# A graph network with experts on one core: residual rows stored to the output tensor, expert results scatter-added onto it, closing copy left out

### Which function is being tuned?

```python
x = x + L0_gnn(layernorm(x), ...)      # relational graph layer
x = x + L0_ffn(layernorm(x), ...)      # the better half of the nodes
x = x + L1_gnn(layernorm(x), ...)      # graph attention
x = x + L1_ffn(layernorm(x), ...)      # the last layer:
    gate_scores = x @ Wg + bg
    _, idx = jax.lax.top_k(gate_scores, K)            # K = 2 of E = 8
    mask = jax.nn.one_hot(idx, E, dtype=x.dtype).sum(axis=-2)
    h = gelu(einsum('td,edh->teh', xf, W1) + b1)      # 256 -> 512
    y = einsum('teh,ehd->ted', h, W2) + b2            # 512 -> 256
    out = einsum('ted,te->td', y, mf)
```

### What does the change do?

Stage 9 stores the residual rows to `out`, and the expert results are scatter-added onto `out`. The table `sums_out` and the two closing copies are gone. `out` is made 256 rows longer, for the spare rows: `NP` becomes the length of `out` and of the padded input `x`, and `NR` takes the old value of `NP` at all other places (tables, index limits), which keep their sizes.

```diff
-NP = NT * P
+NR = NT * P
+NP = NR + 2 * P
...
-    sums_out = dram("sums_out", [NP + 2 * P, D])
...
-                        sp.dma_start(sums_out[2 * q * P:2 * (q + 1) * P, :].rearrange("(j p) d -> p j d", p=P), x3[:, q % 3, :, :]).then_inc(x3_out[q % 3], 16)
+                        sp.dma_start(out[2 * q * P:2 * (q + 1) * P, :].rearrange("(j p) d -> p j d", p=P), x3[:, q % 3, :, :]).then_inc(x3_out[q % 3], 16)
...
-            copied = sem("s11_copied")
...
-            def copy_out(eng, k):
-
-                for b in range(2):
-                    eng.wait_ge(y_out[b], 16 * (TILES // 2))
-                half = slice(k * (NP // 2), (k + 1) * (NP // 2))
-                eng.dma_start(out[half, :].rearrange("(q r) d -> q (r d)", r=16),
-                              sums_out[half, :].rearrange("(q r) d -> q (r d)", r=16)).then_inc(copied, 16)
-                eng.wait_ge(copied, 32)
...
-                    copy_out(sp, 0)
...
-                        pool.indirect_dma_start(out=sums_out[:, :], in_=y[:, s, :], in_offset=None,
+                        pool.indirect_dma_start(out=out[:, :], in_=y[:, s, :], in_offset=None,
                                                 out_offset=bass.IndirectOffsetOnAxis(ap=ids[:, s:s + 1], axis=0),
                                                 compute_op=ALU.add).then_inc(y_out[s % 2], 16)
...
-                    copy_out(act, 1)
```

More of the change, by code:

```diff
@@ L49 @@
 PAIRS = NT // 2
-CAP = NP + 2 * P
+CAP = NR + 2 * P
 TILES = 2 * NT + 2 * X
@@ L85, in dram @@
         return nc.dram_tensor(name, shape, dt, kind="Internal").ap()
[L87 to L90, removed]
-    sums_out = dram("sums_out", [NP + 2 * P, D])
+    rel_table = dram("rel_table", [R * NR, D])
+    h_rows = dram("h_rows", [NR, D])
+    x2_rows = dram("x2_rows", [NR + P, D])
+    xp_table = dram("xp_table", [NR + P, EXT])
     exp_rows = dram("exp_rows", [X * CAP + X * P, EXT])
@@ L155, in gnn_kernel @@
         sums_of = ExitStack()
-        sums = at(sums_of, "sums", [P, HALVES, NP + P])
+        sums = at(sums_of, "sums", [P, HALVES, NR + P])
         gather_of = ExitStack()
@@ L856, in _ @@
                     v.tensor_scalar(spare[:, :], lane[:, :], float(KEEP), None, ALU.is_ge).then_inc(spare_done, 1)
-                    v.tensor_scalar(beyond[:, :], lane[:, :], float(NP - KEEP - P), None, ALU.add).then_inc(spare_done, 1)
+                    v.tensor_scalar(beyond[:, :], lane[:, :], float(NR - KEEP - P), None, ALU.add).then_inc(spare_done, 1)
                     v.wait_ge(spare_done, 3)
@@ L889, in _ @@
                     v.tensor_copy(write_at[:, :], token[:, :])
-                    v.tensor_scalar(read_at[:, :], token[:, :], float(NP - 1), None, ALU.min)
+                    v.tensor_scalar(read_at[:, :], token[:, :], float(NR - 1), None, ALU.min)
         end_stage()
@@ L943, in gather_skip @@
                     def gather_skip(t, b):
-                        pool.indirect_dma_start(out=skip[:, b, :], out_offset=None, in_=x2_rows[0:NP, :],
+                        pool.indirect_dma_start(out=skip[:, b, :], out_offset=None, in_=x2_rows[0:NR, :],
                                                 in_offset=bass.IndirectOffsetOnAxis(ap=read_at[:, t:t + 1], axis=0)).then_inc(skip_in[b], 16)
@@ L1112, in gnn_kernel @@
         end_stage()
-        sums = at(ctx, "sums8", [P, HALVES, NP + P])
+        sums = at(ctx, "sums8", [P, HALVES, NR + P])
         edge_info = ExitStack()
@@ L1258, in gather @@
                     def gather(s, b):
-                        pool.indirect_dma_start(out=rows[:, b * BATCH + s, :], out_offset=None, in_=xp_table[0:NP, :],
+                        pool.indirect_dma_start(out=rows[:, b * BATCH + s, :], out_offset=None, in_=xp_table[0:NR, :],
                                                 in_offset=bass.IndirectOffsetOnAxis(ap=index[:, b, s:s + 1], axis=0)).then_inc(gathered[b], 16)
@@ L1273, in _ @@
                     for j in range(KR):
-                        pool.indirect_dma_start(out=rows[:, BATCH + j, :], out_offset=None, in_=xp_table[0:NP, :],
+                        pool.indirect_dma_start(out=rows[:, BATCH + j, :], out_offset=None, in_=xp_table[0:NR, :],
                                                 in_offset=bass.IndirectOffsetOnAxis(ap=tail_index[:, j:j + 1], axis=0)).then_inc(tail_in, 16)
@@ L2172, in _ @@
                     pool.iota(tile_i[:, :], pattern=[[1, TILES]], base=0, channel_multiplier=0).then_inc(made10, 1)
-                    pool.iota(rest_i[:, :], pattern=[[P, 2]], base=NP, channel_multiplier=1).then_inc(made10, 1)
+                    pool.iota(rest_i[:, :], pattern=[[P, 2]], base=NR, channel_multiplier=1).then_inc(made10, 1)
                 @block.vector
@@ L2202, in _ @@
                     then(v.scalar_tensor_tensor(out=row[:, 1, :], in0=in_gap[:, :], scalar=float(P), in1=row[:, 0, :], op0=ALU.mult, op1=ALU.add))
-                    v.tensor_scalar(blank[:, 0, :, D].bitcast(I32), row[:, 1, :], float(NP), None, ALU.add).then_inc(filled, 1)
-                    v.tensor_scalar(blank[:, 1, :, D].bitcast(I32), row[:, 0, :], float(NP + P), None, ALU.add).then_inc(filled, 1)
+                    v.tensor_scalar(blank[:, 0, :, D].bitcast(I32), row[:, 1, :], float(NR), None, ALU.add).then_inc(filled, 1)
+                    v.tensor_scalar(blank[:, 1, :, D].bitcast(I32), row[:, 0, :], float(NR + P), None, ALU.add).then_inc(filled, 1)
                     then(v.tensor_scalar(many[:, :], many[:, :], 1.0, None, ALU.add))
```

### What did one profiled run look like?

The page is one execution under the profiler, slowest core; times in us unless marked ns, Lnnn a source line. Parts: engine busy times, 40 slices in busy tenths (PEclk is TensorE's granted clock), DMA queues, the critical chain, the costliest instruction groups (busy, mean ns, idle before and its releaser), DMA issues. The chain is left out here.

```text
span 6628.2 us, 114498 instructions
## 1 busy us (share of the span) xinstructions
PE 4704.7 (71%) x25073; PEld 4033.2 (61%) x25073; DVE 3983.4 (60%) x11854; ACT 1982.2 (30%) x4950; POOL 4262.0 (64%) x4656
## 2 busy tenths in 40 slices
PE   9965555555555558599276777776766767599997
PEld 4445555555555556599265656565655557599996
DVE  5565555555555559522577777777777768644442
ACT  3310000000000006133144444444444434366664
POOL 1257777777777767255677777777777738544443
PEclk9987777777777779699677777767777775599998
DMA  8843333333333339111444444444444435444445
GB/s 313 319 168 105 104 104 104 104 105 105 104 104 104 105 102 306 44 63 63 146 114 113 113 114 113 113 113 113 114 113 113 113 117 181 143 71 72 72 71 129
DMA packets 376353, 810.49 MB, mean 122 GB/s; under 512 B 88803, under 2 KB 234803, under 8 KB 362453
## 3 DMA queue, kind: packets, MB, share of 16 engines
q0 software_dynamic: 209712, 525.20, 30.1%
q1 hardware_dynamic: 138836, 160.68, 7.7%
q10 hardware_dynamic: 27568, 122.44, 5.0%
HBM read 578.58 MB, written 242.27 MB: 124 GB/s over the span
## 5 line engine op out<-in xcount | busy, mean ns | idle before, releaser
L1259 POOL DMA_INDIRECT s_rows<-xp_table,s_index x1664 | 1654.5, 994 | 507.1 <-issue 449.8
L347 POOL DMA_INDIRECT s_rows<-rel_table,s_staged x1664 | 1580.1, 950 | 520.0 <-issue 496.5
L373 PE MATMUL s_part<-s_pick,s_rows 128*128 128x128 f32 x6656 | 1198.0, 354 | 903.5 <-DMA s_rows<-rel_table,s_staged 704.3
L373 PEld LDWEIGHTS s_part<-s_pick,s_rows 128*128 128x128 f32 x6656 | 1109.8, 260 | 992.3 <-DVE s_pick L381 919.0
L1383 PE MATMUL s_part<-s_pick,s_scaled 128*128 128x128 f32 x6656 | 1422.3, 371 | 378.4 <-DVE s_scaled L1548 351.1
L1383 PEld LDWEIGHTS s_part<-s_pick,s_scaled 128*128 128x128 f32 x6656 | 1192.6, 263 | 575.0 <-issue 277.8
L394 DVE TENSOR_TENSOR sums<-sums,s_part 128x256 f32 x1666 | 702.0, 421 | 933.9 <-PE s_part L373 754.8
L1563 DVE SCALAR_TENSOR_TENSOR sums<-sums,s_old_share,s_part 128x256 f32 x1666 | 793.6, 476 | 418.7 <-PE s_part L1383 281.2
L1295 ACT ACTIVATE s_apart<-window,s_local 128x128 f32<-128x128 f32 x1664 | 531.6, 390 | 1148.9 <-PE s_part L1383 1087.9
L1548 DVE TENSOR_TENSOR s_scaled<-s_rows,s_share 128x256 f32<-128x256 f32 x1664 | 687.5, 413 | 74.6 <-issue 73.5
L2291 POOL DMA_INDIRECT sums_out<-s_y,s_ids x212 | 334.0, 1575 | 485.7 <-DVE s_ids L2400 470.7
(11 more groups left out here) (357 smaller groups left out, 5486.8 us busy)
## 6 DMA issues: line engine op xcount, KB each, us to landing
rel_table<-s_rows ACTq DMA_DIRECT2D x98, 1024.0 KB
s_rows<-exp_rows SPq DMA_DIRECT2D x212, 132.0 KB, 2.1
s_rows<-rel_table,s_staged POOLq DMA_INDIRECT x1664, 2.7
s_rows<-xp_table,s_index POOLq DMA_INDIRECT x1664
s_edges<-edge_rows SPq DMA_DIRECT2D x208, 80.0 KB
xp_table<-s_xp ACTq DMA_DIRECT2D x49, 264.0 KB, 3.9
s_x<-in_x SPq DMA_DIRECT2D x98, 128.0 KB, 4.2
s_x<-in_x SPq DMA_DIRECT2D x49, 256.0 KB
```

What stands on the lines that cost most here:

```text
L347: pool.indirect_dma_start(out=rows[:, s, :], out_offset=None, in_=rel_table[:, :], in_offset=bass.IndirectOffsetOnAxis(ap=staged[:, 2 * s ...
L373: mm = pe.matmul(part[s % PARTS][:, k, :], rows[:, s, k * P:(k + 1) * P], pick[:, s % PICKS, :], start=True, stop=True)
L1259: pool.indirect_dma_start(out=rows[:, b * BATCH + s, :], out_offset=None, in_=xp_table[0:NP, :], in_offset=bass.IndirectOffsetOnAxis(ap=in ...
```

### How fast was the old version?

| | before |
|---|---|
| time, median of 3 runs | 6628.99 us (6628.88 to 6632.55) |
| profiled execution, span | 6628.2 us, 114498 instructions |
| busy TensorE / VectorE / GpSimd / ScalarE | 4704.7 / 3983.4 / 4262.0 / 1982.2 us |
| device memory read / written | 578.58 / 242.27 MB |

### What did the forecast say?

The prediction took TensorE to bound the expert tiles and the closing copy to stand in the open at the end. Sum: 6629.0 - 41.7 = 6587.3 us; forecast 6587 us, between 6580 and 6596.

### Faster or slower?

Change in run time: -0.55%.

| | before | after |
|---|---|---|
| time, median of 4 runs each | 6629.86 us (6628.88 to 6632.55) | 6592.91 us (6589.81 to 6594.56) |
| ratio, 95% interval | | 0.9945 (0.9931 to 0.9958) |
| profiled execution: its time; span | 6628.2 us (span) | 6589.81 us; span 6587.8 us |
| device memory read / written | 578.58 / 242.27 MB | 565.73 / 229.43 MB |

The kernel became 37 us faster (6629.86 - 6592.91), some 5 us less than the 41.7 us for which the longer closing copy had taken. The removed traffic is there in full: 12.85 MB less read and 12.84 MB less written, and 12.85 MB is two copies of 6272 KB.

A forecast was written before the change was run, and what follows sets the result against it.

The forecast's parts named there:

- what bounds the stage: Expert tiles: TensorE is the limit, busy for all 30.00 us; scatter-adds have room, 1.557 us of issue per 3.7 us tile.
- the danger that did not come: Expert tiles: adds landing more slowly on the output tensor could cost 42 us in all; chance of same time 0.02.
- the term of 41.7 us: Closing copy at the kernel's end: nothing overlaps it, so removing it saves its whole length, 41.7 us.
- shifts in other stages: Other stages: tables lying at other addresses could add or take a few microseconds.

### Why was the prediction right, and which term was off?

**The main cause.** The change is faster because the end of the program waited for the closing copy, 41.7 us, and what is left there without it, GpSimd's drain, is shorter: 5.58 us. From the landing of the last scatter-add to the end of the program it was 42.1 us before and 6.0 us after, 36.1 us less, and the medians fell by 37.0 us, from 6629.86 to 6592.91. With the copy alone taken out and the old target kept, the kernel took 6594.02 us; with the new target and a copy of the same size put back, it took 6629.53 us. So the copy is worth all of the gain, and the new target nothing that these runs could measure (ratio to the kernel before 0.9997, 0.9988 to 1.0007).

**Right: what bounds the stage.** The prediction said that TensorE bounds the expert tiles and that the adds have room. After the change TensorE is still busy for 30.00 of 30 us at a granted clock of 1.00, 2.4 GHz, and the 212 adds span 785.6 us against 785.3.

**Right: the danger that did not come.** The strongest way to no gain was that adds onto the output tensor land more slowly. The last one takes from its start until GpSimd passes its wait 3.8 us before (6582.3 to 6586.1) and 3.9 after (6577.9 to 6581.8). The Trainium skill, in "Perfetto Trace Analysis", section "DMA Instruction — SWDGE (GPSIMD)", says that the profile's end of such an instruction is the end of its descriptor generation and not of the data's movement. The trace agrees: the last add's record ends after 1.55 us, at 6579.5, and its wait is passed 2.3 us later. Landing has to be read from the waiter.

**Mis-sized: the term of 41.7 us.** The prediction said that nothing overlaps the copy, so that its removal takes its whole length away. Something did overlap it: at the end of the last block GpSimd runs a drain of 5.58 us, in both kernels, and the program waits for all engines. Before, it began together with the copy and was done 36 us ahead of it. Without the copy it is the last thing left, so what can be taken away is the copy's length less the drain's, 41.7 - 5.6 = 36.1 us; the branch and the barrier around it, some 0.4 us, come in both. With 36.1 the sum would have been 6629.0 - 36.1 = 6592.9 us, which is the measured median. The 6587 us of the prediction was 6 us too low. That the time still fell inside the range of 6580 to 6596 us is luck as far as the drain goes: the range allowed for shifts in other stages, and the drain had not been seen. The drain was then taken out by itself: the changed kernel fell from 6592.91 to 6585.08 us, while the kernel before, with the copy to hide it, stayed where it was (6629.43 us).

**Why the page misled.** "No engine computes" was read as "no engine does anything". The busy columns leave sequencer instructions out, and the chain of waits ends with the last operation of an engine: what sequencers and DMA queues do behind it stands in no row. The chain of the changed kernel ends like this (start us, us, what):

```profile
6577.64 0.31 issue
6577.94 1.55 POOL out L2280
```

That is 6579.5, and the span is 6587.8: 8.3 us of the end stand in no row of the chain, just as the chain of the kernel before ended at 6583.9 and left out the whole copy:

```profile
6582.30 1.55 POOL sums_out L2291
```

Nor do the waits name the cause; SyncE's last wait in the changed kernel (total us, times, longest) is put down to TensorE's sequencer:

```profile
SPq L2256 <- PEq L2256: 22.1, 1, 22.1
```

TensorE's drain was over at 6576.5 (6574.2 and 2.25 us), 11 us before the wait ended. The one that came last was GpSimd, as the run without its drain shows, where the same wait is 5.6 us shorter:

```profile
SPq L2256 <- PEq L2256: 16.5, 1, 16.5
```

**Left open.** The six profiled runs reach the first scatter-add at between 5792.3 and 5801.0 us. That difference does not come from the new target of the stores. The stage that holds them runs from the end of the drain before it to the start of its own. The two drains of the kernel before, then of the kernel after (count, ns, start):

```profile
L1208 POOLq DRAIN  x1: 14313/14313/14313, 5356.6 to 5356.6; - x1
L1803 POOLq DRAIN  x1: 7897/7897/7897, 5755.5 to 5755.5; - x1
```

```profile
L1208 POOLq DRAIN  x1: 16025/16025/16025, 5350.8 to 5350.8; - x1
L1803 POOLq DRAIN  x1: 7895/7895/7895, 5751.2 to 5751.2; - x1
```

That is 384.6 us before (5370.9 to 5755.5) and 384.4 after (5366.8 to 5751.2), and between these and 386.5 in the other four runs. The graph-attention stage ahead of it, which the change does not touch, took 2187.5 us before and 2180.8 after; why is open. The difference is as large as the term in question, so the term is read from the end of each trace and not from the difference of two spans. What GpSimd does during its drain is open too.

### What carries over to other kernels?

When the last work of a program or a block is taken away, ask what ends second to last, sequencer instructions included: only the distance to that is gained. Compare the end of the chain of waits with the span, and look up the closing line of the block in the trace when the two differ. In this kernel GpSimd's drain behind indirect DMAs took 5.58 us after their landing had been waited for, and at the program's end, where no other engine worked longer, all of it was paid.

### What did the runs show of the hardware?

GpSimd's drain took 5.58 us in the last block although its adds had all landed, the same within 3 ns in four kernels (5579, 5582, 5579, 5582 ns), whether a copy of 12.8 MB ran beside it or nothing did. The Trainium skill, in "VectorE: DVE Perf Modes", section "The DRAIN you can't avoid", gives the DRAIN of the pre- and postamble as constant, about 12 ns on all five engines. The trace comes near that where the engines stand idle: at the barriers between the stages the drains of the kernel before have medians of 7 ns (SyncE), 8 (ScalarE), 13 (TensorE), 19 (VectorE) and 40 (GpSimd). At the end of the last block of the kernel after it has 7 ns for SyncE but 522 for VectorE, 1169 for ScalarE, 2252 for TensorE and 5582 for GpSimd. Three of these only last until their engine's own last operation ends. ScalarE's drain, for one, runs from 6573.0 to 6574.2, and its last gelu from 6572.99 to 6574.13; in the kernel before, where ScalarE's drain comes behind the copy, it took 8 ns. GpSimd's is the odd one: its last record ends at 6579.5, before its drain begins.

GpSimd's other drains show what goes with the long time. Seven at the barriers between stages took at most 40 ns, and the one of a stage without indirect DMAs (L741) lasts until the last instruction that GpSimd had in hand ends, at 2666.25. These rows of the kernel before (count, ns, starts), with ScalarE's drain of 8 ns, and then that instruction (start us, us, what):

```profile
L108 POOLq DRAIN  x7: 34/40/40, 2.5 to 5426.3; - x7
L741 POOLq DRAIN  x1: 5801/5801/5801, 2660.5 to 2660.5; - x1
...
L2266 ACTq DRAIN  x1: 8/8/8, 6627.9 to 6627.9; - x1
```

```profile
2660.88 5.37 POOL L764 IOTA s_slot_i<- 128x6272 int32 x1
```

So the long drain with nothing on record beneath it is seen in this trace only behind indirect DMAs.

Two earlier stages, which also end with indirect DMAs, close with such a drain as well: 7.4 us from 3176.0 and, as shown above for L1803, 7.9 us from 5755.5. The first of the two in the kernel before, then the windows over both (busy us of each engine, TensorE clock, DMA share, GB/s):

```profile
L936 POOLq DRAIN  x1: 7407/7407/7407, 3176.0 to 3176.0; - x1
```

```profile
3176.00:3183.40 7.40, 0.00 (x0) 0.00 (x0) 0.00 (x0) 0.00 (x0) 0.00 (x0) 0.50 0.00 0
...
5755.50:5763.40 7.90, 0.00 (x0) 0.00 (x0) 0.00 (x0) 0.00 (x0) 0.00 (x0) 0.50 0.00 0
```

No engine and no DMA engine is busy in either. Whether a stage's end would come earlier without its drain was not tried.
